# Reordering VectorE's work inside the steps of a two-stage attention block

**Profiler page.** The page is one execution under the profiler, slowest core; times in us unless marked ns, Lnnn a source line. Parts: engine busy times, 40 slices in busy tenths (PEclk is TensorE's granted clock), DMA queues, the critical chain, the costliest instruction groups (busy, mean ns, idle before and its releaser), DMA issues.

```text
span 702.9 us, 15423 instructions
## 1 busy us (share of the span) xinstructions
PE 648.0 (92%) x5412; PEld 460.9 (66%) x5412; DVE 471.8 (67%) x1327; ACT 430.5 (61%) x1366; POOL 191.5 (27%) x338
## 2 busy tenths in 40 slices
PE   6999999987999998998998999999998999989997
PEld 4788999864546554555555555556776777767785
DVE  3786788966776876676786677664665556765552
ACT  5677797846656665665665566644555666656541
POOL 2020034412340322023040301101455555545300
PEclk9999999999999998999998999998998999999999
DMA  4200011010212120203122123115110111110001
GB/s 107 21 1 2 1 41 49 2 50 4 63 21 59 23 66 16 65 17 65 21 70 49 28 53 73 39 17 155 55 54 11 54 55 54 53 45 12 10 1 37
DMA packets 55640, 28.44 MB, mean 40 GB/s; under 512 B 28658, under 2 KB 52782, under 8 KB 55566
## 3 DMA queue, kind: packets, MB, share of 16 engines
q1 hardware_dynamic: 55566, 27.47, 16.0%
HBM read 26.71 MB, written 0.74 MB: 39 GB/s over the span
## 4 chain that ended last, share of the span: by engine, by line
PE 69%; ACT 12%; DVE 11%; issue 6%; POOL 0%; SPq 0%; DMA 0%; DVEq 0%; ACTq 0%
PE bank L1637 9%; PE bank L1610 8%; PE bank L1450 7%; PE bank L1602 6%; PE bank L1431 6%; ACT pr L795 5%; PE bank L1652 4%; DVE nmax L1156 3%; PE bank L1685 3%; ACT P L812 2%; PE bank L1680 2%; PE bank L1559 2%; PE bank L1441 2%; PE bank L1408 2%; PE bank L1435 2%
## 5 line engine op out<-in xcount | busy, mean ns | idle before, releaser
L795 ACT ACTIVATE pr<-bank,nmax 128x512 f32<-128x512 f32 x160 | 108.6, 684 | 108.1 <-DVE nmax L1156 106.1
L1637 PE MATMUL bank<-pT,vS 128*64 128x512 f32 x320 | 89.3, 636 | 21.4 <-issue 12.2
L1156 DVE TENSOR_REDUCE nmax<-bank 128x1 f32<-128x512 f32 x160 | 102.5, 682 | 4.5 <-PE bank L1602 2.8
L812 ACT ACTIVATE P<-bank,nmax 128x154 f32<-128x154 f32 x160 | 60.2, 389 | 38.2 <-DVE nmax L1174 37.6
L533 POOL TENSOR_TENSOR P<-P,rden 128x616 f32<-128x616 f32 x40 | 48.6, 1214 | 113.1 <-DVE rden L1161 113.1
L1036 DVE TENSOR_TENSOR X<-X,bank 128x320 f32<-128x320 f32 x84 | 40.7, 485 | 44.2 <-PE bank L1450 40.0
L1450 PE MATMUL bank<-w_o,oT 128*128 128x160 f32 x320 | 62.0, 317 | 5.7 <-DVE kL L1087 5.1
L1450 PEld LDWEIGHTS bank<-w_o,oT 128*128 128x128 f32 x320 | 47.4, 195 | 30.2 <-issue 16.4
L681 ACT ACTIVATE P<-bank,nmax 128x150 f32<-128x150 f32 x160 | 59.7, 395 | 4.3 <-DVE sta L956 4.3
L1610 PEld LDWEIGHTS bank<-ident,pr 64*128 64x128 f32 x1280 | 47.1, 141 | 23.2 <-issue 18.8
L1431 PE MATMUL bank<-GV,PT 128*128 128x162 f32 x320 | 60.6, 311 | 0.8 <-DVE sta L970 0.7
(11 more groups left out here) (265 smaller groups left out, 1595.5 us busy)
## 6 DMA issues: line engine op xcount, KB each, us to landing
R<-recips SPq DMA_DIRECT2D x40, 128.0 KB, 3.4
w_o<-in_L_xattn_a_wo SPq DMA_DIRECT2D x20, 160.0 KB, 2.5
raw_q<-in_L_xattn_a_wq SPq DMA_DIRECT2D x20, 128.0 KB, 2.9
wkx<-in_L_xattn_a_wk SPq DMA_DIRECT2D x10, 256.0 KB, 2.8
wvx<-in_L_xattn_a_wv SPq DMA_DIRECT2D x10, 256.0 KB, 3.5
rawt_q<-in_L_xattn_a_wq SPq DMA_DIRECT2D x60, 32.0 KB, 2.4
raw_k<-in_L_xattn_a_wk SPq DMA_DIRECT2D x10, 128.0 KB, 2.1
raw_v<-in_L_xattn_a_wv SPq DMA_DIRECT2D x10, 128.0 KB, 2.1
```

The lines of the kernel that those rows point to most:

```text
L795: act.activation(pr[:, u % 2, h, j, :], score_bank(s), ACT.Exp, bias=nmax[:, u % 2, h, j:j + 1], accum_out=den[:, u % 2, h, j:j + 1]).then ...
L812: ins = act.activation(P2[:, w % 3, i, 0:T], bank[s % 3][:, j * T:(j + 1) * T], ACT.Exp, bias=nmax2[:, w % 3, i:i + 1], accum_out=den2[:, ...
L1156: dve.tensor_reduce(nmax[:, u % 2, h, j:j + 1], score_bank(s), AX.X, ALU.max, negate=True)\
L1637: ins = pe.matmul(bank[5][64 * h:64 * h + 64, :], vS[:, m % 2, k, lo:lo + 64], pT[:, y % 2, h, :, :, :].rearrange("p t f q -> p (t f q)"), ...
```

**Starting point.**

| | before |
|---|---|
| median of 3 runs | 702.75 us |
| profiled execution, time / span | 704.94 / 702.9 us |
| TensorE busy (PE) | 648.0 us, 92% |
| VectorE busy (DVE) | 471.8 us, 67% |
| ScalarE busy (ACT) | 430.5 us, 61% |
| TensorE busy in 200-300, 300-400, 400-500 us (self) | 92.6, 91.7, 92.4 us |
| mean granted clock there | 0.97, 0.97, 0.97 |
| TensorE busy in 500-560 and 560-660 us (cross) | 56.5, 95.9 us |
| mean granted clock there | 0.94, 1.00 |
| 4 us slices with a clock under 0.75 after 200 us | 268-276, 380-388, 480-488, 540-544 us |

**Reference program.**

```python
def _attention(x, ctx, wq, wk, wv, wo, bo):
    q = (x @ wq).reshape(B, N, HEADS, DHEAD).transpose(0, 2, 1, 3)
    k = (ctx @ wk)...; v = (ctx @ wv)...
    sim = jnp.einsum('bhid,bhjd->bhij', q, k) * SCALE
    attn = jax.nn.softmax(sim, axis=-1)
    out = jnp.einsum('bhij,bhjd->bhid', attn, v)
    return out.transpose(0, 2, 1, 3).reshape(B, N, INNER) @ wo + bo

n = _layer_norm(x, ln1_g, ln1_b)
x = x + _attention(n, n, a1_wq, ...)            # self: 512 keys
n = _layer_norm(x, ln2_g, ln2_b)
x = x + _attention(n, context, a2_wq, ...)      # cross: 154 keys
x = _geglu_ff(_layer_norm(x, ln3_g, ln3_b), ff_w1, ...) + x
```

**Change tried.**

`turns1(z)` lists the turns of step z, in the order in which TensorE makes them. Output rows o now come before values v, and p before K, Q and V. Norms' turned rows of the self and the first cross layers move by one to six steps. In VectorE's step the output product comes first, then only the leading turns of the kinds o, p, v and V; all others (low parts of keys and queries, norms' rows, and what follows them in the list) come after the step's maxima. `added` counts the leading ones.

```diff
-AT_SELF = {8: ("T_1",), 16: ("F_1",), 17: ("x_1_0",), 20: ("x_1_1",), 28: ("n1_m_1",), 29: ("n1_t_1",),
-           56: ("n2_m_0",), 57: ("n2_t_0",), 76: ("K_0",), 77: ("Q_0",), 78: ("V_0",)}
-AT_CROSS = {10: ("n2_m_1",), 11: ("n2_t_1",), 30: ("n3_m_0",), 31: ("n3_t_0",)}
+AT_SELF = {8: ("T_1",), 16: ("F_1",), 17: ("x_1_0",), 20: ("x_1_1",), 30: ("n1_m_1",), 31: ("n1_t_1",),
+           62: ("n2_m_0",), 63: ("n2_t_0",), 76: ("K_0",), 77: ("Q_0",), 78: ("V_0",)}
+AT_CROSS = {11: ("n2_m_1",), 13: ("n2_t_1",), 31: ("n3_m_0",), 33: ("n3_t_0",)}
...
+    if 0 <= u - 2 < UNITS and j >= 2:
+        names.append(f"o_{u - 2}_{j - 2}")
     if u < UNITS and u % 2 == 0 and j >= 2:
         names.append(f"v_{u // 2}_{j - 2}")
-    if 0 <= u - 2 < UNITS and j >= 2:
-        names.append(f"o_{u - 2}_{j - 2}")
     names += AT_SELF.get(z, ())
     w = z - CROSS_AT
     if w >= 0:
         c, odd = divmod(w, 2)
-        if c + 1 < UNITS:
-            names += [f"V_{c + 1}"] if odd else [f"K_{c + 1}", f"Q_{c + 1}"]
         if 0 <= c - 3 + odd < UNITS:
             names.append(f"p_{c - 3 + odd}_{1 - odd}")
         names += AT_CROSS.get(w, ())
+        if c + 1 < UNITS:
+            names += [f"V_{c + 1}"] if odd else [f"K_{c + 1}", f"Q_{c + 1}"]
     return names
+
+def added(z):
+    kinds = [n[0] in "opvV" for n in turns1(z)] + [False]
+    return kinds.index(False)
...
             for z in range(CROSS_AT + LAST2):
                 w = z - CROSS_AT
-                if z >= 1:
-                    for name in turns1(z - 1):
-                        after_turn(name)
                 if z >= 10 and z % 4 == 2 and z < STEPS1 + 10:
                     out1((z - 10) // 4)
+                if z >= 1:
+                    for name in turns1(z - 1)[:added(z - 1)]:
+                        after_turn(name)
...
                     max1(z)
                 if 0 <= w < STEPS2:
                     max2(w)
+                if z >= 1:
+                    for name in turns1(z - 1)[added(z - 1):]:
+                        after_turn(name)
```

**Estimate beforehand.** TensorE was taken to bound both attention stages, busy 93% of the self stage. From 702.75 us, 17 came off for self-stage waits, 2 for the cross stage and 10 for the clock: about 674 us, range 665 to 687.

**Outcome.** Change in run time: -2.5%.

The kernel after takes 684.62 us (median of 4 runs, 681.70 to 686.86) against 702.93 us before (4 runs, 699.17 to 704.52): 18.3 us less, a ratio of 0.9745 with a 95% interval of 0.9689 to 0.9800.

A forecast was written before the change was run, and what follows sets the result against it.

The forecast's parts named there:

- TensorE's value matmuls wait for a product: Self stage: value matmuls wait for VectorE's output product behind the queries' low part, 21.4 us; product first, 17 off.
- New waits of about 4 us: Self stage: 4 us of waiting kept, mostly values waiting until a low part behind the maxima frees their bank.
- The cross stage gains 2 us: Cross stage: output rows no longer wait 5.1 us for keys' low parts, which now end later; 2 us off.
- The clock falls after long stands: Three falls in self stage, one after 500 us, 3.4 us lost each; three of four vanish, 10 us off.
- The further thought: Self stage: longest product waits, up to 3.2 us, come where norms' turned rows share the step.
- The strongest way to slower: Self stage: deferred low parts hold turned banks, 0.69 us in two steps of 40 units; near 718 us, slower 0.02.
- The two terms on waits: Less waiting of TensorE: 17 us off in the self stage and 2 us off in the cross stage.
- The rival: VectorE's step: the gain comes from maxima no longer behind low parts; product alone then 697 us or more; no chance given.

**Why the prediction came out as it did.**

The main cause is the place of the output product alone. With only that product moved ahead of the low part, and everything else as before, the kernel took 679.9 us against 701.69: 21.8 us of gain, where the full change gives 18.3. With the product put behind the maxima and all the rest of the change kept, it took 734.66. The forecast of 674 us had this cause right and was 10.6 us too low; the measured 684.62 lies 2.4 us inside the upper end of its range. Its terms in turn:

1. *TensorE's value matmuls wait for a product that stands behind the queries' low part; put first, that wait goes.* Right. The wait fell from 21.4 to 0.8 us in the trace. The wait was on the path: TensorE stood, VectorE sat idle for 1.41 us ahead of the low part, and in the kernel after the product starts with no idle time before it. (TensorE was busy 92% of the self stage, not 93%, which changes nothing.)

2. *New waits of about 4 us, for low parts that hold a bank behind the maxima.* Right in kind, too small. The kernel after waits 2.9 us for keys' low parts and 1.8 + 2.2 + 1.0 for queries', 7.9 in the self stage. Undoing this one part of the change, with the new turn order and norms' steps kept, gave 680.68 us; the product with low parts behind the maxima in the self stage alone gave 685.92 on the same chip. So that part costs likely some 5 us, though the intervals of these two overlap. The argument that a value product of 1 us covers it overlooked steps with another turn next in line: with a batch's last rows of the first layer, or the first cross values, TensorE waited 1.0 to 2.2 us.

3. *The cross stage gains 2 us, since output rows no longer wait for keys' low parts.* Wrong: it gains none. Those waits (5.1 us before) are gone, but in the cross stage after TensorE waits 4.2 us for other turns (2.2 for values, 2.0 for norms' rows), and queries now follow output rows into the same bank and wait for the rows' addition. A steady unit went from 8.5 to 8.8 us. With the cross stage put back as before, the kernel took 686.61 us, no different from 684.62, and its twenty cross units took 162.9 us against 164.6.

4. *The clock falls after long stands; three of four falls vanish, 10 us.* All four are gone in the profiled execution after: the mean granted clock went from 0.978 to 0.999. But the step was wrong in two ways. Only two of the four falls came with a stand for the product (3.25 and 3.20 us). The third came with a stand of 1.73 us for the addition of output rows, the fourth with one of 1.88 us for a keys' low part. And the price was too high. A fall was priced at 8 us x 0.43, but TensorE was busy for only 6.59 of those 8 us; the rest is standing that the waits already count. 6.59 x 0.43 is 2.8 us and not 3.4. The further thought that the norms' rows, which share the step of the two longest stands, bring the falls did not hold either: moving those rows alone gave 704.05 us, no gain. In its profiled execution 18.4 of the 21.4 us of waits stayed, and its other nine executions were granted 0.979 to 0.995, where the kernel before had 0.973 to 0.990.

5. *The strongest way to slower: low parts that hold the banks cost more than the product gains.* The direction was there, with likely some 5 us of cost, a tenth of the 55 that it was priced at: the low parts were waited for in single steps, or for 0.2 us, and not for their whole 0.69 us in every step.

How much was clock can be read where the turns keep their old order. With the product alone, the profiled execution is 25.4 us shorter than that of the kernel before (704.94 to 679.5). TensorE stood 16.6 us less (54.9 to 38.3): 20.6 us of waits for the product are gone, and 4.5 us came back as waits for exponentials (3.1 to 5.3 us) and for turned probabilities (0.6 to 2.9). Its busy time, for the same matmuls, is 8.8 us less (648.0 to 639.2), about what the clock gives: (0.992 - 0.978) x 648.0 = 9.1, an estimate. The 13 executions of the kernel before on that chip agree on the size: 706.63 us at a mean clock of 0.973, 698.58 at 0.990, and a straight line through all 13 gives 5.9 us for 0.01, so 8.3 us for 0.014.

For the full change the forecast of 17 + 2 + 10 = 29 us became 16.6 + 6.6 - 4.9 = 18.3. The two terms on waits made 19 us; TensorE stood 16.6 us less. The clock made 10; the busy time fell by 6.6. The clock alone would have given more, (0.999 - 0.978) x 648.0 = 13.6 us by the same estimate, so the change also made TensorE's work some 7 us longer. Most of that seems to belong to its cross half: with the cross stage put back, the busy time was 639.9 us at a clock of 0.992, where the estimate gives 638.9. The 4.9 us come from the executions compared: the profiled one before, from which the losses were read, took 2.0 us more than the median, and the one after 2.9 us less.

The rival, that earlier maxima help because exponentials wait for them, falls. ScalarE's wait for maxima was 106.1 us before, 68.0 after, and 68.7 in the kernel with the product behind the maxima, the slowest of all. Handling every turn ahead of the maxima again, with all else as after, raised it to 97.8 us, and that kernel took 680.68. Earlier maxima did spare TensorE some waiting for exponentials, 5.3 us with the product alone against 1.6 after, but the low parts put behind them cost it more, 7.9 us against 0.7 before.

**What to carry to other kernels.**

In an engine's program-order list, put first what the busiest engine waits for and what has been ready longest; an operation that still awaits a fresh product does not belong ahead of it. Once that one move is made, measure it alone: here the rest of a reordering, each part with a plausible wait behind it, gave nothing that the runs show, or likely cost some 5 us. A turn moved behind other work keeps its bank, so ask which turn takes that bank next, step by step, special steps too. And do not add a price for the slower clock over a stretch to the stands inside that stretch: the standing would count twice.

**What the runs showed of the hardware.**

TensorE's clock fell with stands of quite different length, and not with each of them. These are the stands at the four falls after 200 us in the kernel before (start, us, engine, line, [idle before, releaser]) and the windows of the last two falls:

```profile
269.41 1.97 PE L1637 MATMUL bank<-pT,vS 128*64 128x512 f32 x4 [3.25 <-issue]
...
382.21 1.98 PE L1637 MATMUL bank<-pT,vS 128*64 128x512 f32 x4 [3.20 <-DVE oT L1143]
...
479.43 0.50 PE L1441 MATMUL bank<-nTh,wh_q 128*128 128x512 f32 x1 [1.73 <-DVE X L1036]
...
538.15 1.04 PE L1450 MATMUL bank<-w_o,oT 128*128 128x160 f32 x4 [1.88 <-DVE kL L1087]
```

```profile
480.00:488.00 8.00, 8.00 (x65) 0.57 0.83 219
540.00:544.00 4.00, 4.00 (x24) 0.50 0.16 43
```

With stands of 0.7 to 1.4 us the same kernel kept 1.00 from 200 to 264 us. The kernel after stands 1.68 us for the same addition of output rows and keeps 1.00 from 456 to 484 us:

```profile
459.55 0.50 PE L1450 MATMUL bank<-nTh,wh_q 128*128 128x512 f32 x1 [1.68 <-DVE X L1042]
```

The kernel with the product behind the maxima stood for 2.0 us or more in nearly every unit and was granted 0.95 on average from 200 to 500 us; it fell to 0.61 in 188 to 192 us behind a stand of 1.98 us and kept 1.00 from 344 to 364 us around one of 2.57 us:

```profile
186.89 1.23 PE L1646 MATMUL bank<-pT,vS 128*64 128x512 f32 x4 [1.98 <-DVE oT L1149]
...
349.48 1.08 PE L1646 MATMUL bank<-pT,vS 128*64 128x512 f32 x4 [2.57 <-issue]
```

So the length of a single stand did not decide whether the clock fell; what did is open. The Trainium skill (TensorE: Matmul & The Clock Gate, What's actually happening) says that the throttled state is the default and that activity releases it. The traces agree on the second part: in the kernel before the clock, 0.57 in 268 to 276 us, was back at 1.00 in 276 to 280 us, while TensorE went on working (busy 4.00 of these 4 us). That the throttled state is the default, no run here shows.
